# One fused cross-attention and FFN kernel: the FFN's buffers laid over attention's, its first rows prepared in the end of attention, and the projection spread over three heads

## The chip, the cores and the metric

The kernel runs on one core of a Trainium2 chip. The metric is the device time of one launch in microseconds (us); the median of three runs is given, with the lowest and the highest. A profile is one further execution taken by the hardware profiler; its times are that execution's own. Engines are called PE (matmul), DVE (vector), ACT (activation), POOL (GpSimd) and SP (the queue from which most DMAs are issued). Each engine works through its own program in order, and semaphores are what joins them.

## What is computed

The reference is one layer on 2048 tokens of 512 features: a layer norm, a quantised cross-attention over 2048 context tokens with 16 heads of 32, a projection and residual, then a second layer norm and a gated FFN in 8-bit floats.

```python
# attention, on y = layernorm(x):
q = fq_sym((y @ Wq + bq) * scale); k = fq_sym(ctx @ Wk + bk); v = fq_sym(ctx @ Wv + bv, over tokens)
p = softmax(q @ k.T)                      # per head, 2048 x 2048
p = round(p / (max(p) / 255)) * (max(p) / 255)
x1 = x + (p @ v) @ Wp + bp
# FFN, on z = layernorm(x1), every operand rounded to float8 e4m3:
gate = gelu(z @ w_gating[0]); up = z @ w_gating[1]     # 512 -> 2048
out = x1 + (gate * up) @ w_linear                      # 2048 -> 512
```

## The kernel before, in words

Three functions follow one another, each a block with its own program for every engine, and at the end of a block all engines meet. `projections` (L77) makes the keys `k3T`, values `vint` and integer queries. `attention` (L474) runs 16 tiles of 128 queries (t) by 16 heads (h), T = 16 t + h, 256 steps in all. `ffn` (L947) runs four chunks of 512 tokens (c) by 16 blocks of 128 hidden features (h).

In a step of attention PE makes four score matmuls of 512 keys each, three into `scores_most` (two buffers) and one into `scores_last` (one buffer). DVE goes over them twice (L815), first over 1536 and then over 512 keys: it copies the scores to `staged` (three buffers) and carries the row's minimum along. ACT makes the bias (L896) and the exponential (L912), which writes 8-bit probabilities into `prob`. SP transposes them by DMA (L582, L585). For two heads of each group of four the bytes travel in pairs to `wordsT`, and POOL takes them apart into `probT` (`split`, L634, two casts of 1.9 us a group). PE multiplies `probT` by the values (`pv`, L669), for a group of four heads in two halves, the first of which waits for both splits and both other transposes.

The order on each engine is written out by hand. On PE (L774 to L779) a step is the last score matmul of head h, then the three first ones of head h + 1, then that head's jobs (L730). The jobs of a tile t are, by head: 1 and 2 PV of the previous tile's third group, 3 query transposes, 4 and 5 PV of its fourth group, 6 reciprocal rows, 8 and 9 PV of t's first group, 10 query transposes, 12 and 13 PV of t's second group (`pv(NG * t + 1, ...)`, L764), 14 and 15 the projection of tile t - 1 (`project`, L697: four chunk products in fp32 and, behind the last, the residual). All of them use one PSUM bank, `misc`, so each waits until its predecessor's result has been copied out.

POOL's order in a tile (L647 to L660) is: `split` of group 0, repeat of the queries, the store of x1 of tile t - 2, rounding of weight piece 2t, `split` of group 1, the biased residual, `split` of group 2, rounding of weight piece 2t + 1, `split` of group 3. The 32 pieces are the FFN's weights, rounded to 8-bit floats and kept in DRAM (`wg_scratch`, `wl_scratch`). ACT makes their magnitudes (`weight_magnitudes`, L871) at heads 7 and 15, and `round_weights` (L619) waits for that.

The residual rows x1 go to DRAM tile by tile. In the end of attention SP reads the first twelve tiles back into `staged` (L592), DVE makes their means and variances (L857 to L859) and those of the last tile, and the engines meet. The FFN then loads x1 and its weights into buffers of its own (L1014 to L1022). For each tile DVE makes y, the normalised rows rounded to float8 (L1090), and casts it (L1094); PE transposes y (L1144), ACT copies it to `yT` (L1035). A block of the FFN is four gate and four up matmuls, ACT's copies and Gelu, DVE's product, ACT's magnitude, DVE's rounding (L1110, L1114), and four output matmuls (L1154) that follow four blocks later.

```python
for T in range(TILES):                 # PE, L774
    scores(T, 3)
    if T + 1 < TILES:
        for u in range(3):
            scores(T + 1, u)
    jobs(T // H, T % H)
```

## Time and profile before

| | |
|---|---|
| runs: median, lowest, highest | 1141.48, 1140.75, 1145.92 us |
| profiled execution: own time, span of the core | 1143.58, 1141.5 us |
| granted TensorE clock, mean | 0.837 |
| PE busy | 909.7 us (80%) |
| DVE busy | 963.8 us (84%) |
| ACT busy | 863.3 us (76%) |
| POOL busy | 592.7 us (52%) |

In rows of the timeline the first number is the start in us from the start of the span, the second how long it took, then engine, line, operation and tile, and in square brackets the idle time of the engine before it and who ended that. A row with "x3" joins three instructions that follow one another. "SPq" rows are DMAs as SP issues them. In rows of waits the numbers are us in total, times, and the longest.

### The profile page before, as it was taken

What the parts mean: (1) busy time and instruction counts of PE and PEld (TensorE: products, weight loads), DVE (VectorE), ACT (ScalarE), POOL (GpSimd) and SP (SyncE); (2) the same over time, 40 slices, a digit from 0 to 9 for tenths busy, and PEclk for the clock granted to TensorE, in tenths of its full rate; (3) what the DMA queues carried; (4) which work ended last, traced back from release to release, by engine and by line L of the source; (5) the groups of instructions that cost most, each with busy time, mean ns of one, the idle gap of its engine ahead of it and who ended that gap; (6) DMA issues with size and microseconds to landing.
All of it is one profiled execution on the core that took longest, in us unless ns stands there. A gap on an engine that the chain in (4) does not pass through costs nothing. (4 is left out here: it accounts for less than half of the span.)

```text
span 1141.5 us, 20522 instructions
## 1 busy us (share of the span) xinstructions
PE 909.7 (80%) x7267; PEld 402.7 (35%) x7284; DVE 963.8 (84%) x1608; ACT 863.3 (76%) x1273; POOL 592.7 (52%) x447
## 2 busy tenths in 40 slices
PE   7999997778788777778786787786878634999996
PEld 3444342233333333333333333333333222444442
DVE  4798897999999999999999999998999746676775
ACT  1111154999999998998999998998999705888886
POOL 1121170667877877877678778677786630000000
PEclk9999997677777777886887977867767877999998
DMA  8566523899999989999999999999999959000101
GB/s 266 124 155 155 123 73 92 144 178 179 182 170 194 185 163 199 173 183 185 182 184 182 186 185 183 162 197 154 189 175 167 182 171 334 35 3 36 38 31 44
DMA packets 471013, 175.15 MB, mean 153 GB/s; under 512 B 438656, under 2 KB 449408, under 8 KB 470912
## 3 DMA queue, kind: packets, MB, share of 16 engines
q1 hardware_dynamic: 461968, 148.94, 68.2%
q0 software_dynamic: 7936, 23.08, 6.7%
q10 hardware_dynamic: 1008, 1.84, 0.5%
q8 instruction: 58, 0.95, 0.4%
q14 instruction: 43, 0.35, 0.1%
HBM read 49.15 MB, written 15.60 MB: 57 GB/s over the span
## 5 line engine op out<-in xcount | busy, mean ns | idle before, releaser
L912 ACT ACTIVATE prob<-staged_scores,bias 128x2048 uint8<-128x2048 f32 (+1 forms) x256 | 513.0, 2004 | 50.0 <-DMA wordsT<-prob 29.2
L815 DVE CUSTOM_DVE_ANT_0 staged_scores<-scores_most,zero,stats 128x1536 f32<-128x1536 f32 x256 | 462.6, 1807 | 8.6 <-PE scores_most L726 8.2
L726 PE MATMUL scores_most<-k3T,q3T 96*128 96x512 bf16 x768 | 280.0, 486 | 4.7 <-ACTq L937 4.7
L641 POOL CAST probT<-wordsT 128x2048 uint16<-128x2048 uint8 x128 | 240.5, 1896 | 72.2 <-DMA wordsT<-prob 70.9
L815 DVE CUSTOM_DVE_ANT_0 staged_scores<-scores_last,zero,least 128x512 f32<-128x512 f32 x256 | 207.2, 809 | 45.8 <-PE scores_last L726 14.4
L726 PE MATMUL scores_last<-k3T,q3T 96*128 96x512 bf16 x256 | 123.7, 483 | 111.4 <-DVE floor L815 110.7
L680 PE MATMUL misc<-probT,vint 128*32 128x128 f16 x4096 | 108.9, 269 | 66.6 <-POOL probT L641 41.0
L680 PEld LDWEIGHTS misc<-probT,vint 128*32 128x32 f16 x4096 | 82.1, 120 | 145.2 <-issue 126.8
L726 PEld LDWEIGHTS scores_most<-k3T,q3T 96*128 96x128 bf16 x768 | 88.9, 116 | 110.2 <-issue 69.8
L622 POOL TENSOR_SCALAR w_sig<-w_sig 128x768 f32<-128x768 f32 x32 | 67.9, 2123 | 95.6 <-ACT w_sig L875 95.6
L726 PEld LDWEIGHTS scores_last<-k3T,q3T 96*128 96x128 bf16 x256 | 25.6, 100 | 185.1 <-DVE floor L815 164.9
L896 ACT ACTIVATE bias<-floor,log 128x1 f32<-128x1 f32 x256 | 72.5, 283 | 17.5 <-DVE floor L815 17.2
L1110 DVE SCALAR_TENSOR_TENSOR summed<-shifted,act_b 128x512 f32<-128x512 bf16 x64 | 44.2, 691 | 46.3 <-ACT shifted L1050 46.3
L251 ACT CAST krep<-kf 128x512 bf16<-128x512 f32 x16 | 9.9, 618 | 80.2 <-DVE kf L394 80.2
L223 POOL TENSOR_TENSOR kf<-kf,krep 128x512 f32<-128x512 f32 x16 | 18.5, 1158 | 100.2 <-ACT krep L251 100.2
L1175 PE MATMUL ps_gate<-yT,wg 128*128 128x512 bf16 x250 | 65.6, 382 | 1.9 <-ACT yT L1035 1.1
L1180 PE MATMUL ps_up<-yT,wg 128*128 128x512 bf16 x252 | 65.7, 381 | 0.2
L1154 PE MATMUL ps_out<-wl,hid 128*128 128x512 bf16 x249 | 64.0, 379 | 2.2 <-DVE hid L1114 1.8
L291 PE MATMUL ps_k<-Wkv,cols 128*128 128x512 f32 x128 | 59.8, 610 | 6.1 <-DMA cols<-in_ctx_columns_dram 5.9
L702 PE MATMUL misc<-Wp,attnT 128*128 128x512 f32 x128 | 61.6, 605 | 1.7 <-ACT attn L882 0.9
L627 POOL TENSOR_TENSOR w_out<-w_in,w_sig 128x768 bf16<-128x768 f32 x32 | 58.2, 1819 | 2.5
L624 POOL TENSOR_TENSOR w_in<-w_in,w_sig 128x768 f32<-128x768 f32 x32 | 58.1, 1816 | 2.7
(115 smaller groups left out, 1246.8 us busy)
## 6 DMA issues: line engine op xcount, KB each, us to landing
w_in<-in_L_ffn_w_gating_dram POOLq DMA_DIRECT2D x32, 256.0 KB, 3.1
x_in<-in_x_dram SPq DMA_DIRECT2D x16, 256.0 KB, 2.8
cols<-in_x_columns_dram SPq DMA_DIRECT2D x4, 1024.0 KB, 5.8
xres<-in_x_dram SPq DMA_DIRECT2D x16, 256.0 KB, 3.4
w_in<-in_L_ffn_w_linear_dram POOLq DMA_DIRECT2D x32, 128.0 KB, 3.2
wg_scratch<-w_out POOLq DMA_DIRECT2D x32, 128.0 KB, 2.2
x_scratch<-x POOLq DMA_DIRECT2D x16, 256.0 KB, 3.2
x1c<-x_scratch SPq DMA_DIRECT2D x4, 1024.0 KB, 10.5
```

The lines of the kernel that those rows point to most:

```text
L291: last = nc.tensor.matmul(out[:, :], cols[:, G % 2, c, (n % QUAD) * P:(n % QUAD + 1) * P], weights[:, c, start:start + D], start=(c == 0), ...
L622: nc.gpsimd.tensor_scalar(w_sig[:, :], w_sig[:, :], E4M3_LEAST, None, ALU.max).then_inc(s_wsig, 1)
L641: nc.gpsimd.tensor_copy(halves_out[:, G % GROUPS_KEPT, j, :, :, :], word_bytes[:, i % 2, :, :, :]).then_inc(s_split, 1)
L680: last = nc.tensor.matmul(pm[j * HD:(j + 1) * HD, 0:P], vint[:, kb, g * P + j * HD:g * P + (j + 1) * HD], probT[:, G % GROUPS_KEPT, j, kb, ...
L702: nc.tensor.matmul(pm[:, :], attnT[:, c, :], Wp[:, c, :], start=(c == 0), stop=False, skip_group_check=True)
L726: nc.tensor.matmul(out, q3T[0:PARTS * HD, h, :], k3T[0:PARTS * HD, h, u * BANK:(u + 1) * BANK], start=True, stop=True).then_inc(s_scores, 1)
L815: return nc.vector.tensor_tensor_reduce(staged[:, T % STAGES, u * BANK:(u + n) * BANK], scores, zero[:, :].broadcast_to([P, n * BANK]), st ...
L896: nc.scalar.activation(bias[:, T % 2:T % 2 + 1], floor[:, T % 2:T % 2 + 1], ACT.Identity, bias=log255[:, :]).then_inc(s_bias, 1)
L912: nc.scalar.activation(out, src, ACT.Exp, bias=bias[:, T % 2:T % 2 + 1], scale=-1.0, accum_out=sums[:, t % 2, h:h + 1]).then_inc(s_exp, 1)
L1154: last = nc.tensor.matmul(ps_o[a][:, :], hid[:, (c * HT + h) % HID_BUFFERS, a * P:(a + 1) * P], wl[:, h, :], start=(h == 0), stop=(h == HT ...
L1175: last = nc.tensor.matmul(ps_g[b][:, :], wg[:, 0, k, h * P:(h + 1) * P], yT[:, k, c * TC:(c + 1) * TC], start=(k == 0), stop=(k == DC - 1))
L1180: last = nc.tensor.matmul(ps_u[b][:, :], wg[:, 1, k, h * P:(h + 1) * P], yT[:, k, c * TC:(c + 1) * TC], start=(k == 0), stop=(k == DC - 1))
```

## The change

- The x1 buffer of the FFN (`x1c`), its standard deviations and three semaphore sets are made ahead of attention and given to both functions (`begun`). `staged` and the projection's weight `Wp` now lie inside `x1c`; the FFN's weights and `yT` lie inside `k3T` (`ffn_layout`), which is free when the last score matmul has run.
- SP, at attention's end, no longer reads 3 MB into `staged` in one DMA. It waits for the stores of twelve x1 tiles, for the last score and for all weight stores, reads x1 in three DMAs of four tiles into `x1c`, the first quarter of the FFN's weights, then transposes y of tiles 0 to 3 by DMA straight into `yT`, and then issues the other three quarters of the weights.
- DVE makes the statistics in three groups of four tiles. After the second group it normalises the last attention tile, makes y of tiles 0 to 3, and goes on with the third group. ACT takes their square root between its last jobs.
- In the last tile ACT's magnitudes move from head 15 to head 11 and POOL's last rounding moves ahead of the `split` of group 2.
- On PE, PV of the second group moves from heads 12 and 13 to 11 and 12 (ACT's copy from 13 to 12), and the projection from heads 14, 15 to 13, 14, 15 with one, two and one chunk products and the residual.
- In the FFN PE's transposes of y and ACT's copies are gone. y of tiles 4 to 15 is made by DVE one tile in each block from the second on, and transposed by DMA from SP.

```diff
 def attention(...):
+    x1c, std, rstd, _, s_w, s_x1c, s_y0 = begun
-        Wp = sb("Wp", [P, DC, D], FP32)
+        Wp = x1c[:, LATE:NT, :]
-        staged = sb("staged_scores", [P, STAGES, KEYS], FP32)
+        staged = x1c[:, 0:LATE, :].rearrange("p (s a) d -> p s (a d)", s=STAGES)
+        wg_s, wl_s, yT = ffn_layout(k3T)
...
                 sp.wait_ge(s_x1out, 16 * LATE)
-                sp.dma_start(staged[:, :, :].rearrange("p s (a d) -> p (s a) d", d=D),
-                             x1_d[0:LATE * P, :].rearrange("(a p) d -> p a d", p=P)).then_inc(s_again, 16)
+                sp.wait_ge(s_scores, 4 * TILES)
+                sp.wait_ge(s_wout, 32 * WN)
...
+                for c in range(LATE // FIRST_ROWS):
+                    x1_rows_in(c)
+                ffn_weights_in(0)
+                for t in range(FIRST_ROWS):
+                    sp.wait_ge(s_y16, t + 1)
+                    sp.dma_start_transpose(yT[:, :, t * P:(t + 1) * P], y16[t]).then_inc(s_y0, 16)
+                for i in range(1, W_PARTS):
+                    ffn_weights_in(i)
...
                     split(NG * t + 1)
                     if t > 0:
                         biased_residual(t - 1)
+                    if t + 1 == NT:
+                        round_weights(2 * t + 1)
                     split(NG * t + 2)
-                    round_weights(2 * t + 1)
+                    if t + 1 < NT:
+                        round_weights(2 * t + 1)
                     split(NG * t + 3)
...
-                    if t < NT and h in (12, 13):
-                        if h == 12 and t + 1 < NT:
+                    if t < NT and h in (11, 12):
+                        if h == 11 and t + 1 < NT:
                             pe.wait_ge(s_q3T, 2 * t + 3)
-                        if h == 12 and t + 1 == NT:
+                        if h == 11 and t + 1 == NT:
                             pe.wait_ge(s_attn, NG * t + 1)
-                        pv(NG * t + 1, h - 12)
-                    if t > 0 and h in (14, 15):
-                        if h == 14 and t < NT:
+                        pv(NG * t + 1, h - 11)
+                    if t > 0 and h == 13:
+                        if t < NT:
                             pe.wait_ge(s_attn, NG * t + 2)
-                        project(t - 1, 2 * h - 28)
-                        project(t - 1, 2 * h - 27)
+                        project(t - 1, 0)
+                    if t > 0 and h == 14:
+                        project(t - 1, 1)
+                        project(t - 1, 2)
+                    if t > 0 and h == 15:
+                        project(t - 1, 3)
...
+                late_stats(0)
+                dve.wait_ge(s_kept, NT - LATE - 1 + FIRST_ROWS)
+                nc.vector.tensor_scalar(x1_mv[:, 0:FIRST_ROWS, 1], x1_mv[:, 0:FIRST_ROWS, 1], EPS, None, ALU.add).then_inc(s_var, 1)
+                late_stats(1)
+                dve.wait_ge(s_std, 1)
+                nc.vector.reciprocal(rstd[:, 0:FIRST_ROWS], std[:, 0:FIRST_ROWS]).then_inc(s_rstd, 1)
                 normalise(NT - 1)
-                for i, t in enumerate(STATS_LATE):
-                    row_stats(NT - LATE - 1 + i, t)
-                    moments(NT - LATE - 1 + i, t)
+                dve.wait_ge(s_rstd, 1)
+                dve.wait_ge(s_wr, WN)
+                for t in range(FIRST_ROWS):
+                    nc.vector.tensor_scalar(y8[t], x1c[:, t, :], x1_mv[:, t, 0:1], rstd[:, t:t + 1],
+                                            ALU.subtract, ALU.mult, saturate=False).then_inc(s_y8, 1)
+                    if t > 0:
+                        dve.wait_ge(s_y8, t)
+                        nc.vector.tensor_copy(y16[t - 1], y8[t - 1]).then_inc(s_y16, 1)
...
+                late_stats(2)
                 row_stats(NT - 1, NT - 1)
...
-                for h in range(1, 6):
+                for h in range(1, 4):
+                    jobs(NT, h)
+                act.wait_ge(s_var, 1)
+                nc.scalar.activation(std[:, 0:FIRST_ROWS], x1_mv[:, 0:FIRST_ROWS, 1], ACT.Sqrt).then_inc(s_std, 1)
+                for h in range(4, 6):
                     jobs(NT, h)
...
 def ffn(...):
-                for c in range(NC):
-                    sp.dma_start(x1[:, c * TT:(c + 1) * TT, :], ...)
-                    if c == 0:
-                        weights(sp, 0)
-                for i in range(1, PIECES):
-                    weights(sp, i)
+                c = NC - 1
+                sp.dma_start(x1[:, c * TT:(c + 1) * TT, :],
+                             x1_d[c * TC:(c + 1) * TC, :].rearrange("(a p) d -> p a d", p=P)).then_inc(s_x1[c], 16)
+                for t in range(TT, NT):
+                    sp.wait_ge(s_y16, t + 1 - TT)
+                    sp.dma_start_transpose(yT[:, :, t * P:(t + 1) * P], y16[:, t - TT, :]).then_inc(s_yT[t // TT], 16)
...
-                        if first and h < NC - 2:
-                            layer_norm(h + 2)
+                        if first and 0 < h <= NT - TT:
+                            layer_norm(TT + h - 1)
```

## Rows read from the trace of the kernel before

**Rows 1.** Table of a stretch (attention): length, busy time of each engine, clock, DMA share.
```profile
core 0: us, PE busy (x) PEld busy (x) DVE busy (x) ACT busy (x) POOL busy (x), PEclk, DMA share, GB/s
189.90:913.30 723.40, 551.04 (x5859) 240.68 (x5857) 668.06 (x1058) 661.21 (x907) 533.35 (x390) 0.77 0.98 179
```

**Rows 2.** Waits between 189.8 and 913.5 us: who waited for whom.
```profile
PE misc L680 <- POOL probT L641: 33.5, 26, 2.7
...
DVE staged_scores L815 <- PE scores_last L726: 14.4, 22, 1.9
...
DVE staged_scores L815 <- PE scores_most L726: 8.2, 14, 2.7
```

**Rows 3.** Timeline of tile 14, from DVE's second pass of head 6 to head 12.
```profile
835.08 0.81 DVE L815 CUSTOM_DVE_ANT_0 staged_scores<-scores_last,zero,least 128x512 f32<-128x512 f32 x1
...
837.01 2.00 ACT L912 ACTIVATE prob<-staged_scores,bias 128x2048 uint16<-128x2048 f32 x1
...
839.01 0.83 ACT L875 ACTIVATE w_sig<-w_in 128x768 f32<-128x768 f32 x1
...
848.34 3.74 POOL L641 CAST probT<-wordsT 128x2048 uint16<-128x2048 uint8 x2
...
851.81 0.81 DVE L815 CUSTOM_DVE_ANT_0 staged_scores<-scores_last,zero,least 128x512 f32<-128x512 f32 x1
...
852.29 1.04 PE L680 MATMUL misc<-probT,vint 128*32 128x128 f16 x32 [1.26 <-POOL probT L641]
```

**Rows 4.** Timeline of tile 15, head 8: PE's PV half and DVE's next two passes.
```profile
889.35 1.05 PE L680 MATMUL misc<-probT,vint 128*32 128x128 f16 x32 [4.18 <-DMA probT<-prob]
...
890.97 0.81 DVE L815 CUSTOM_DVE_ANT_0 staged_scores<-scores_last,zero,least 128x512 f32<-128x512 f32 x1 [1.88 <-PE scores_last L726]
...
892.25 1.82 DVE L815 CUSTOM_DVE_ANT_0 staged_scores<-scores_most,zero,stats 128x1536 f32<-128x1536 f32 x1 [0.46 <-PE scores_most L726]
```

**Rows 5.** Timeline of tile 0, head 12: DVE's second pass and PE's PV half.
```profile
224.12 0.81 DVE L815 CUSTOM_DVE_ANT_0 staged_scores<-scores_last,zero,least 128x512 f32<-128x512 f32 x1
...
224.67 1.04 PE L680 MATMUL misc<-probT,vint 128*32 128x128 f16 x32 [1.32 <-POOL probT L641]
```

**Rows 6.** Timeline where tile 15 begins: two chunk products, DVE's second pass of head 0.
```profile
860.70 1.88 PE L702 MATMUL misc<-Wp,attnT 128*128 128x512 f32 x4
...
863.70 0.81 DVE L815 CUSTOM_DVE_ANT_0 staged_scores<-scores_last,zero,least 128x512 f32<-128x512 f32 x1 [0.89 <-PE scores_last L726]
```

**Rows 7.** Timeline of the joint between attention and FFN, and the second chunk's first gate.
```profile
911.34 2.00 ACT L912 ACTIVATE prob<-staged_scores,bias 128x2048 uint16<-128x2048 f32 x1
...
916.48 0.43 SPq L592 DMA_DIRECT2D staged_scores<-x_scratch  x1
...
924.45 0.37 ACT L882 ACTIVATE attn<-misc,vout 128x128 f32<-128x128 f32 x1 [8.99 <-PE misc L680]
...
929.95 0.69 DVE L805 BATCH_NORM_STATS2 bn<-staged_scores 128x6 f32<-128x512 f32 x1 [2.40 <-DMA staged_scores<-x_scratch]
...
942.42 0.69 DVE L805 BATCH_NORM_STATS2 bn<-x 128x6 f32<-128x512 f32 x1
...
943.83 0.38 SPq L1017 DMA_DIRECT2D x1c<-x_scratch  x1
...
955.21 1.49 PE L1175 MATMUL ps_gate<-yT,wg 128*128 128x512 bf16 x3 [1.15 <-ACT yT L1035]
...
965.79 1.28 SPq L1007 DMA_DIRECT2D wl<-wl_scratch  x1
...
1003.20 1.03 PE L1175 MATMUL ps_gate<-yT,wg 128*128 128x512 bf16 x4
```

**Rows 8.** Timeline of DVE in the FFN: two y in a row, and a block without y.
```profile
957.00 0.54 DVE L1090 TENSOR_SCALAR y<-x1c,x_mv,rstd 128x512 fp8e4<-128x512 f32 x1
...
957.91 0.54 DVE L1090 TENSOR_SCALAR y<-x1c,x_mv,rstd 128x512 fp8e4<-128x512 f32 x1
...
1112.13 0.69 DVE L1110 SCALAR_TENSOR_TENSOR summed<-shifted,act_b 128x512 f32<-128x512 bf16 x1 [0.69 <-ACT shifted L1050]
```

**Rows 9.** SP's transposes into `probT`: issue to landing, least, median, longest.
```profile
DMA to landing us min/median/max: 4.2/4.9/8.5
```

More of the change, by code:

```diff
@@ L74, in carry @@
     eng.sem_inc(passed, 1)
+W_PIECES = 2 * NT
+W_PARTS = 4
+FIRST_ROWS = BANK // P
 def projections(nc, x2, xT_d, cT_d, A_Wq, A_bq, A_Wkv, A_bkv, keep):
@@ L513, in attention @@
         w_sig = sb("w_sig", [P, WC], FP32)
+        y16 = [w_in[:, :].bitcast(BF16)[:, t * D:(t + 1) * D] for t in range(FIRST_ROWS - 1)] + [w_sig[:, :].bitcast(BF16)[:, 0:D]]
+        y8 = [w_sig[:, :].bitcast(FP8)[:, 2 * D + t * D:3 * D + t * D] for t in range(FIRST_ROWS)]
+        wg_s, wl_s, yT = ffn_layout(k3T)
         ps_most = [ctx.enter_context(nc.psum_tensor(f"scores_most{i}", [P, 3, BANK], FP32)) for i in range(2)]
@@ L986, in ffn @@
         ps_o = [pb(f"ps_out{i}") for i in range(TT)]
[L987 to L990 removed]
+        s_yT = [s_y0] + [sem(f"y_transposed{c}") for c in range(1, NC)]
         s_var, s_std, s_rstd, s_y8, s_y16 = (sem("variance_eps2"), sem("std2_done"), sem("rstd2_done"),
@@ L999, in ffn @@
         with nc.Block() as block:
-            def weights(sp, i):
-                w = F // PIECES
-                for a in range(2):
-                    sp.dma_start(wg[:, a, :, i * w:(i + 1) * w],
-                                 wg_d[a, :, i * w:(i + 1) * w].rearrange("(c p) f -> p c f", p=P)).then_inc(s_w[i], 16)
-                n = HT // PIECES
-                sp.dma_start(wl[:, n * i:n * (i + 1), :],
-                             wl_d[n * i * P:n * (i + 1) * P, :].rearrange("(c p) f -> p c f", p=P)).then_inc(s_w[i], 16)
             def store(sp, c):
@@ L1029, in _ @@
                 act.wait_ge(s_var, 1)
-                nc.scalar.activation(std[:, :], x1_mv[:, :, 1], ACT.Sqrt).then_inc(s_std, 1)
-                def y_columns(c):
-                    for t in range(c * TT, (c + 1) * TT):
-                        act.wait_ge(s_yT_ps, t + 1)
-                        nc.scalar.copy(yT[:, :, t * P:(t + 1) * P], y_ps[t % 4]).then_inc(s_yT, 1)
-                y_columns(0)
+                nc.scalar.activation(std[:, TT:NT], x1_mv[:, TT:NT, 1], ACT.Sqrt).then_inc(s_std, 1)
                 def outputs(c):
@@ L1065, in body @@
                         nc.scalar.activation(gelu[:, b, :], gate[:, b, :], ACT.Gelu_apprx_tanh).then_inc(s_gelu, 1)
-                        if first and h < NC - 1:
-                            y_columns(h + 1)
                         if h == LAG - 1 and not first:
@@ L1137, in _ @@
             def _(pe):
-                def y_transposes(c):
-                    for t in range(c * TT, (c + 1) * TT):
-                        pe.wait_ge(s_y16, t + 1)
-                        wait(pe, s_yT, t - 3)
-                        for k in range(DC):
-                            last = nc.tensor.transpose(y_ps[t % 4][:, k, :], y16[:, t % 2, k * P:(k + 1) * P], identb[:, :])
-                        last.then_inc(s_yT_ps, 1)
                 def linear(c, h):
-                    if c == 0 and h == 0:
-                        pe.wait_ge(s_yT, NT)
                     pe.wait_ge(s_hid, c * HT + h + 1)
@@ L1220, in build @@
         projections(nc, x2, A_xT, A_cT, A_Wq, A_bq, A_Wkv, A_bkv, keep)
-        attention(nc, x2, A_Wp, A_bp, A_wg, A_wl, x1_d, wg_d, wl_d, keep, x1_mv)
-      ffn(nc, x1_d, wg_d, wl_d, out2, x1_mv, identb)
+        begun = (
+            sb("x1c", [P, NT, D], FP32),
+            sb("std2", [P, NT], FP32),
+            sb("rstd2", [P, NT], FP32),
+            keep[0],
+            [ctx.enter_context(nc.semaphore(f"weights_in{i}")) for i in range(W_PARTS)],
+            [ctx.enter_context(nc.semaphore(f"x1_chunk_in{i}")) for i in range(T // BANK)],
+            ctx.enter_context(nc.semaphore("first_y_transposed")),
+        )
+        attention(nc, x2, A_Wp, A_bp, A_wg, A_wl, x1_d, wg_d, wl_d, keep, x1_mv, begun)
+        ffn(nc, x1_d, out2, x1_mv, identb, begun)
 _INS = ['x', 'x_columns', 'ctx_2048_columns', 'L0_xattn_Wq', 'L0_xattn_bq', 'L0_xattn_Wkv', 'L0_xattn_bkv', 'L0_xattn_Wp', 'L0_xattn_bp',
```

86 lines of the change are left out of this document (46 added, 40 removed).

## The prediction

> **What bounds the kernel now.** I read the table of stretches first, then the waits of each engine, then the order of time in one query tile, and last the joint between attention and FFN. In the table [rows 1] the reader is to see that attention holds 723.4 of 1141.5 us with DVE busy for 668.1 of them; 41.9 us then pass from the last exponential to the FFN's first matmul [rows 7]. The waits of attention [rows 2] show how tight DVE is: it idled only 14.4 + 8.2 = 22.6 us for PE's scores, while PE idled 33.5 us for POOL's `probT`. So DVE sets the pace, PE has idle time, and that idle time is harmless only where it stands.
>
> Tile 14 shows where it stands [rows 3]. ACT's magnitudes of a weight piece (head 7) end at 839.84 and release POOL; its three rounding operations and four DMA issues last until 848.34, its two splits until 852.08. PE has the scores of head 12 done, runs ahead through those of head 13, and only then, behind head 12, starts the PV of the second head group, at 852.29, having idled 1.26 us for the split. DVE's second pass of head 12 began at 851.81 without a wait. PE thus waits for a split whose end is set by ACT's head 7, and one head of lead hides it.
>
> **The change, part by part.** First, PV of group 1 moves one head earlier (11 and 12 for 12 and 13), with nothing moved on POOL that would bring the split earlier (only in tile 15 does POOL's order change). PE works in order. Behind the waiting PV now stand the last score matmul of head 12 and the three of head 13, for which DVE's two passes wait. What such a wait costs is shown by one that is in the trace, at head 8 of tile 15 [rows 4]: a PV half started at 889.35 after an idle time of 4.18, DVE's second pass behind it at 890.97, 1.62 us after the PV's start, and its next first pass came another 0.46 us late, as the three scores behind took longer than the pass. I apply this to each tile: PV start of before, plus 1.62, less the start of DVE's second pass of head 12. Tile 0 gives 224.67 + 1.62 - 224.12 = 2.17 us [rows 5], tile 14 gives 852.29 + 1.62 - 851.81 = 2.10 [rows 3]; these are the first and the last of fifteen, which lie between 1.6 and 3.1 with mean 2.26. The 0.46 comes with PE at its lower clock (the table has 0.77 granted over attention, so 1.2 and 2.4 GHz both occur); after the longer idle I count it in four of five tiles, 0.37. The stall gives ACT time to catch up, which brings the split earlier against DVE; on the other side ACT's own copy of that PV (now before the exponential of head 12) waits for it too. I take off 0.3. So 2.3 us a tile, 35 us over fifteen tiles. Bounds: with the score matmuls at the higher clock and the split 0.8 us earlier, 1.2 us (18 us); with 0.46 always and no catching up, 2.7 us (41 us). I take 35, as the row of the same wait has the dear form. In tile 15 ACT is late by itself, for a transpose that landed late; I carry 1.3 us there (0 to 3).
>
> Second, the projection goes from two and three chunk products (heads 14, 15) to one, two and two. Beside tile 15's first scores the second batch (two chunks 1.88 us, then x) stands ahead of a score that DVE then waits 0.89 us for [rows 6]; it is the last of fifteen such joints. Of DVE's 22.6 us, 8.3 lie there and 3.5 at heads 13 and 14, some 12 in all; the rest sits at heads 5, 6 and 9. I give back 9 (bounds 4 and 12). Attention: 35 + 1.3 - 9 = +27 us.
>
> Third, the joint. E is the end of the last exponential (913.3 before [rows 7]). Before: the 3 MB of early x1 rows are asked for at 916.48, DVE's first statistics wait for them until 929.95 (E + 16.6), thirteen tiles of 1.04 us end at 943.3, all engines meet, SP starts the FFN's loads at 943.83, and the first gate matmul runs at 955.21 (E + 41.9). After: the first 1 MB, asked for at the same E + 3.2, lands at about E + 9 (a third of 929.95 - 916.48 is 4.5, and the last transposes still run; 8 to 12). DVE: eight rows' statistics 8.3, add and reciprocal 0.8, `normalise` 0.7, four y at 0.92 [rows 8] 3.7: the fourth y stands at E + 22.5. Four more rows and the last one, 5.2, end at E + 27.7. A wait is added on ACT: its Sqrt waits for the first four variances until E + 13.4, and queued behind it stands the last `scaled`, for which PE's reciprocal rows and DVE's `normalise` wait. From that `scaled` (924.45) to the end of `normalise` (929.95 less the 2.40 idle) 3.1 us pass, so `normalise` could start at E + 16.1; DVE comes to it at E + 18.1, and the wait is covered with 2 us over. POOL's last split comes earlier too, as the last weight piece is rounded ahead of it; that gains nothing, since DVE and SP are later. SP is what ends last: behind the four y transposes (E + 23.5) it must issue nine weight DMAs before the engines can meet. Before, sixteen loads of 10.5 MB were issued from 943.83 to 967.07 [rows 7], paced by the data; nine of 4.7 MB are 10.4 us at that pace: E + 33.9. First gate matmul E + 34.5: 7.4 us gained. If SP were never held up, DVE would end it at E + 28.5 (13 us); if it were held until the data have landed, E + 37 (5 us).
>
> The y transposes: 4.9 us land 16 blocks of 128 x 128 for attention (8.5 at the longest) [rows 9], so four rows' 16 blocks take 5 to 8 us, done by E + 31 beside SP's issuing. With each of the four taking 8.5 us in series they would end at E + 54; I take the first, as 8.5 is the longest of 128. The Trainium skill speaks against this step (VectorE: DVE Perf Modes, The three transpose paths and Rules for kernel authors): it has a 128 x 128 block at 390 ns on TensorE and 1309 ns by DMA, and advises TensorE where PSUM will do. By that, 16 blocks in series are an estimated 21 us, the start would be E + 43.5 and the gain gone; no row here has blocks that slow.
>
> Fourth, the FFN's first chunk loses its transposes on PE and copies on ACT; its twelve remaining y go one to a block on DVE. There a block has 0.69 us of DVE idle before `summed` [rows 8], and y with its cast 0.92: 0.3 us over in twelve blocks, 3.6 us on a PE-paced 39 to 40. I take 43 for 48.0 (955.21 to 1003.20), 5 us gained (bounds 2 and 7). Joint and chunk: -12.4.
>
> Sum: +27 - 12.4 = +14.6. On the profiled execution (1143.58, span 1141.5) that is 1158.2; the median of the runs is 1141.48, 2.1 lower, so 1156.
>
> **The rivals.** (a) The split is ahead of PE. If ACT's lag behind DVE shrinks until ACT's head 7 comes some 2 us earlier against DVE, the wait falls away: some 0.3 us a tile stays (5 us), and 5 - 9 - 12.4 = -16.4 makes 1125. For it: ACT does wait on transposes it might no longer wait for. Against: POOL needs 12.2 us from the magnitudes to the end of its splits, and ACT's exponential of head 6 (837.01) starts only 1.1 us after DVE's second pass of that head ends (835.89) [rows 3], so there are not 2 us to shrink. (b) Half of that: 1.2 us a tile, 18 + 1 - 9 - 12.4 = -2, thus 1139 to 1143, no change. (c) The lower clock lasts past the stall: the chunk products of heads 13 to 15 then take twice their 0.94 us and, with the scores, outlast DVE's two passes of 1.82 and 0.81 us; another 1.5 us a tile, 22 us: 1178. Against: behind PV half 1 PE has work without a gap. (d) The joint gains nothing, as the weights' issue or the transposes hold the meeting of the engines as long as the loads did before: 1156 + 7 to 12, 1166. Its point is SP's last weight issue at E + 41.
>
> **How the numbers follow.** Forecast 0.62, with its own range 1147 to 1166; (a) 0.10, (b) 0.13, (c) 0.08, (d) 0.07. About 0.5% (5.7 us) is what a measurement here can tell from no change. (a) is faster; (b) and 0.03 of the forecast's low end are no change; the rest is slower: 0.10, 0.16, 0.74. The range 1138 to 1172 leaves out (a) and (c).
>
> **What would show it.** DVE's wait for `scores_last` rises from 14.4 to about 45 us and sits at head 12; PE's idle time before PV of group 1 grows from about 1 to 3 to 4 us a tile; the last exponential ends near 940 instead of 913.3; waits behind head 15 are gone; the first gate matmul comes 34 to 35 us after E and the second chunk 43 us after that. Wrong it is if DVE does not wait at head 12 (then the split comes earlier than I think), or if the start lies at E + 41 or at E + 29.

## The result, and the profile after

The changed kernel takes 1160.11 us (median of four runs, 1159.06 to 1161.1) beside 1143.7 for the kernel before in the same job (1140.75 to 1146.32): 1.0144 times as long, 95% interval 1.0111 to 1.0177. It is slower by 16.4 us. The two profiled executions, 1161.1 and 1143.58, differ by 17.8 in their spans, and the readings below are made on them.

The table of stretches over attention, columns as in [rows 1]:
```profile
core 0: us, PE busy (x) PEld busy (x) DVE busy (x) ACT busy (x) POOL busy (x), PEclk, DMA share, GB/s
190.58:938.96 748.38, 551.77 (x5859) 246.48 (x5857) 668.50 (x1058) 663.98 (x907) 537.96 (x394) 0.77 0.94 172
```
Attention is 25.0 us longer at the same work: DVE's busy time is what it was (668.1 before), so all of it is idle time. E, the end of the last exponential, went from 913.34 to 938.96. The waits of attention, which answer to [rows 2] (us in total, times, longest):
```profile
PE misc L724 <- POOL probT L682: 70.1, 29, 4.2
...
DVE x1c L863 <- PE scores_last L770: 37.1, 17, 3.5
PE misc L724 <- DMA probT<-prob: 21.2, 14, 5.2
...
DVE x1c L863 <- PE scores_most L770: 10.9, 19, 2.7
```
DVE's waits for scores are 48.0 us where they were 22.6, and that difference, 25.4, is the whole loss. By heads (summed over DVE's passes), the second pass of head 12 waits 34.8 us and the first of head 13 another 7.4; all other heads together have 5.8. One tile, number 12, shows the form (timeline, as [rows 3]):
```profile
770.43 0.83 ACT L943 ACTIVATE w_sig<-w_in 128x768 f32<-128x768 f32 x1
771.35 2.12 POOL L663 TENSOR_SCALAR w_sig<-w_sig 128x768 f32<-128x768 f32 x1 [1.47 <-ACT w_sig L943]
...
779.75 3.73 POOL L682 CAST probT<-wordsT 128x2048 uint16<-128x2048 uint8 x2
...
783.70 1.04 PE L724 MATMUL misc<-probT,vint 128*32 128x128 f16 x32 [4.08 <-POOL probT L682]
...
785.32 0.81 DVE L863 CUSTOM_DVE_ANT_0 x1c<-scores_last,zero,least 128x512 f32<-128x512 f32 x1 [2.38 <-PE scores_last L770]
...
786.60 1.82 DVE L863 CUSTOM_DVE_ANT_0 x1c<-scores_most,zero,stats 128x1536 f32<-128x1536 f32 x1 [0.46 <-PE scores_most L770]
```
POOL's widening (the two casts of a `split`, the CAST row) ends at 783.48, PV starts 0.2 us later after 4.08 us of idle, and DVE's second pass comes 1.62 us behind PV's start with 0.46 more on its next pass: to the hundredth the form of [rows 4].

The joint (timeline, as [rows 7]); E is the end of the first row:
```profile
936.96 2.00 ACT L980 ACTIVATE prob<-x1c,bias 128x2048 uint16<-128x2048 f32 x1
...
945.58 1.72 SPq L615 DMA_DIRECT2D x1c<-x_scratch  x3
...
951.69 0.69 DVE L853 BATCH_NORM_STATS2 bn<-x1c 128x6 f32<-128x512 f32 x1 [11.22 <-DMA x1c<-x_scratch]
...
965.68 1.26 SPq L632 DMA_TRANSPOSE k3T<-w_sig  x1
...
966.99 1.13 SPq L622 DMA_DIRECT2D k3T<-wg_scratch  x2
...
968.25 0.56 POOL L652 DMA_DIRECT2D x_scratch<-x  x1 [18.34 <-ACT x L958]
...
975.29 1.28 SPq L624 DMA_DIRECT2D k3T<-wl_scratch  x1
978.55 0.36 SPq L1074 DMA_DIRECT2D x1c<-x_scratch  x1
...
979.13 1.49 PE L1206 MATMUL ps_gate<-k3T 128*128 128x512 bf16 x3 [11.79 <-PEq L575]
...
1019.29 1.03 PE L1206 MATMUL ps_gate<-k3T 128*128 128x512 bf16 x4
```
The first gate matmul runs at E + 40.2 (before: E + 41.9), the second chunk's 40.2 us after it (before 48.0). From first gate to end of span it is 180.2 us, before 186.3. So +25.6 in attention, -1.7 in the joint, -6.1 in the FFN: +17.8.

### The profile page after: what moved, and what is told of

It reads as the page before. It is cut to its first block and busy times, and to the rows that moved or that the text cites. A ratio compares the mean times of both kernels' runs of the same rounds, so it can differ in the third digit from the quotient of the medians.

```text
span 1159.3 us, 20370 instructions
## 1 busy us (share of the span) xinstructions
PE 908.5 (78%) x7204; PEld 406.0 (35%) x7220; DVE 962.8 (83%) x1610; ACT 855.3 (74%) x1258; POOL 592.5 (51%) x447
## 5 line engine op out<-in xcount | busy, mean ns | idle before, releaser
L980 ACT ACTIVATE prob<-x1c,bias 128x2048 uint8<-128x2048 f32 (+1 forms) x256 | 513.0, 2004 | 37.5 <-DMA wordsT<-prob 19.9
L863 DVE CUSTOM_DVE_ANT_0 x1c<-scores_most,zero,stats 128x1536 f32<-128x1536 f32 x256 | 462.8, 1808 | 11.1 <-PE scores_most L770 10.9
L863 DVE CUSTOM_DVE_ANT_0 x1c<-scores_last,zero,least 128x512 f32<-128x512 f32 x256 | 207.3, 810 | 69.2 <-PE scores_last L770 37.1
L724 PE MATMUL misc<-probT,vint 128*32 128x128 f16 x4096 | 117.1, 283 | 101.3 <-POOL probT L682 70.1
L724 PEld LDWEIGHTS misc<-probT,vint 128*32 128x32 f16 x4096 | 88.4, 126 | 183.2 <-issue 170.9
L770 PEld LDWEIGHTS scores_last<-k3T,q3T 96*128 96x128 bf16 x256 | 25.6, 100 | 179.5 <-DVE floor L863 166.2
L964 ACT ACTIVATE bias<-floor,log 128x1 f32<-128x1 f32 x256 | 72.6, 283 | 18.0 <-DVE floor L863 17.8
L1206 PE MATMUL ps_gate<-k3T 128*128 128x512 bf16 x251 | 65.6, 382 | 13.1 <-PEq L575 11.8
L746 PE MATMUL misc<-x1c,attnT 128*128 128x512 f32 x128 | 65.8, 619 | 2.2 <-DVE attnT L843 2.2
L1185 PE MATMUL ps_out<-k3T,hid 128*128 128x512 bf16 x249 | 64.4, 379 | 3.4 <-DVE hid L1156 2.8
L1211 PE MATMUL ps_up<-k3T 128*128 128x512 bf16 x252 | 66.0, 383 | 0.2
L1099 ACT ACTIVATE shifted<-act_b 128x512 bf16<-128x512 bf16 x64 | 40.5, 632 | 25.7 <-DVE act_b L1167 25.7
```

The lines of the kernel that those rows point to most:

```text
L724: last = nc.tensor.matmul(pm[j * HD:(j + 1) * HD, 0:P], vint[:, kb, g * P + j * HD:g * P + (j + 1) * HD], probT[:, G % GROUPS_KEPT, j, kb, ...
L746: nc.tensor.matmul(pm[:, :], attnT[:, c, :], Wp[:, c, :], start=(c == 0), stop=False, skip_group_check=True)
L770: nc.tensor.matmul(out, q3T[0:PARTS * HD, h, :], k3T[0:PARTS * HD, h, u * BANK:(u + 1) * BANK], start=True, stop=True).then_inc(s_scores, 1)
L863: return nc.vector.tensor_tensor_reduce(staged[:, T % STAGES, u * BANK:(u + n) * BANK], scores, zero[:, :].broadcast_to([P, n * BANK]), st ...
L964: nc.scalar.activation(bias[:, T % 2:T % 2 + 1], floor[:, T % 2:T % 2 + 1], ACT.Identity, bias=log255[:, :]).then_inc(s_bias, 1)
L980: nc.scalar.activation(out, src, ACT.Exp, bias=bias[:, T % 2:T % 2 + 1], scale=-1.0, accum_out=sums[:, t % 2, h:h + 1]).then_inc(s_exp, 1)
```

## The experiments

The experiments were timed beside the kernel before, whose medians were 1142.2 to 1142.6 (the changed kernel beside 1143.7). Ratios to it, with 95% intervals:

| kernel | us, median (range) | ratio |
|---|---|---|
| changed | 1160.1 (1159.1 to 1161.1) | 1.0144 (1.0111 to 1.0177) |
| old order | 1132.2 (1130.2 to 1132.3) | 0.9909 (0.9893 to 0.9926) |
| widening first | 1142.1 (1134.6 to 1148.1) | 0.9986 (0.9959 to 1.0013) |
| late weights | 1155.3 (1154.4 to 1156.5) | 1.0119 (1.0102 to 1.0136) |
| last rounding late | 1157.9 (1155.6 to 1159.8) | 1.0135 (1.0114 to 1.0155) |
| magnitudes at head 6 | 1161.2 (1156.6 to 1169.0) | 1.0159 (1.0133 to 1.0185) |
| widening sooner | 1163.2 (1157.5 to 1165.8) | 1.0173 (1.0129 to 1.0218) |
| before with PV earlier | 1173.8 (1170.8 to 1176.4) | 1.0276 (1.0247 to 1.0305) |
| old order, both joint edits | 1127.3 (1126.3 to 1127.9) | 0.9859 (0.9833 to 0.9884) |
| weights moved behind | 1129.3 (1128.6 to 1132.0) | 0.9886 (0.9851 to 0.9922) |
| the same, magnitudes at head 6 | 1131.6 (1124.2 to 1135.9) | 0.9913 (0.9880 to 0.9946) |
| that, both joint edits | 1127.0 (1123.0 to 1131.6) | 0.9871 (0.9847 to 0.9895) |
| weights moved behind, both joint edits | 1125.0 (1119.6 to 1126.4) | 0.9830 (0.9804 to 0.9856) |

A profile is of one execution. That of the kernel with the magnitudes at head 6 is of its longest (1169.0), that of "the same, magnitudes at head 6" of its shortest (1124.2), so their waits go with these times and not with the medians. The expectations say TensorE for PE and ScalarE for ACT.

**Is it the order?** The order of before, put back in the changed kernel.
```diff
-                    if t < NT and h in (11, 12):
+                    if t < NT and h in (12, 13):
...
-                    if t > 0 and h == 13:
...
+                    if t > 0 and h in (14, 15):
...
-                    if t < NT and h == 12:
+                    if t < NT and h == 13:
                         scaled(t, 1)
```


> The changed kernel with TensorE's and ScalarE's order of before put back in attention: PV of group 1 at heads 12 and 13, its scaling at head 13, the projection's four blocks at heads 14 and 15. All else of the change stays. Theory (the order alone lengthens attention): the last exponential, 938.96 us into the profiled span after the change, comes back to within 3 us of the 913.34 of before, DVE's wait for `scores_last` at head 12 falls from 34.8 us to near 2, and the time is 1160.1 - 25.6 = 1134 (1131 to 1138), which is faster than before by the 7.8 us that the joint and FFN gained. Rival (the shared buffers, the x1 rows kept on the way or the last weight piece rounded earlier delay attention): the time stays above 1145 and the wait at head 12 is small all the same.

Measured 1132.2. Attention's stretch, and DVE's waits in it:
```profile
191.02:910.61 719.59, 539.77 (x5859) 242.10 (x5857) 667.52 (x1058) 662.32 (x908) 538.89 (x394) 0.79 0.98 179
```
```profile
DVE x1c L859 <- PE scores_last L770: 13.5, 18, 2.4
DVE x1c L859 <- PE scores_most L770: 5.2, 7, 2.7
```
The stretch is back at 719.6 us (723.4 before), and DVE's second pass of head 12 waits for nothing. The theory stands: the order alone cost attention its 25 us, and the buffers, the kept rows and the earlier last piece cost it nothing.

**Which of its two parts?** PV alone one head earlier, in the kernel before; the projection stays at heads 14 and 15.
```diff
-                    if t < NT and h in (12, 13):
+                    if t < NT and h in (11, 12):
...
-                    if t < NT and h == 13:
+                    if t < NT and h == 12:
                         scaled(t, 1)
```


> The kernel before with PV of group 1 (and its scaling) one head earlier, at heads 11 and 12, and the projection left as it was, two blocks at head 14 and two at head 15. Theory (two terms: the earlier PV stalls 40 us, and the projection over three heads gives back 15): the stall at heads 12 and 13 is there in full, DVE's other waits, about 22 us, stay, and the time is 1142.5 + 40 = 1182 (1176 to 1186). Rival (what gave back the 15 us is that head 13 is now free of PV, not how the four projection blocks are spread): DVE's waits behind head 13 fall to about 8 us here too and the time is 1165 to 1171, the whole loss that the change showed in attention.

Measured 1173.8, between the two. DVE's waits:
```profile
DVE staged_scores L815 <- PE scores_last L726: 39.6, 27, 2.7
DVE staged_scores L815 <- PE scores_most L726: 11.3, 20, 2.7
```
Of these 50.9 us, heads 12 and 13 have 37.5 and the other heads 13.4. Of the 22.6 of before, then, 9.2 goes merely because PV is out of the way earlier, and 7.6 (13.4 to 5.8) with the projection over three heads; but that spread also lengthens the stall, from 37.5 to 42.2. Net it is worth 2.9 us in waits, no more than the 3.5 by which two kernels with one and the same order in attention differ (18.7 in the old order, 22.2 with both joint edits added). By the medians it is some 7: 31.6 us are lost here, and 24.2 in attention with the spread (16.4, and the 7.8 gained behind attention). Both ideas were half right.

**Is the stall the late widening?** POOL widens ahead of rounding the piece.
```diff
-                    round_weights(2 * t)
                     split(NG * t + 1)
+                    round_weights(2 * t)
```


> The changed kernel with one edit: POOL widens group 1's halves (split of group 4t+1) ahead of rounding weight piece 2t, not behind it, so that the widening no longer waits for ScalarE's magnitudes at head 7. Theory (PV at heads 11 and 12 stalls on that widening, 40 us, while the projection over three heads gives back about 15): DVE's waits at heads 12 and 13 go from 34.8 + 7.4 us to under 5, the waits at the other heads stay at about 8 in all, attention ends 35 us earlier, and the time is 1122 to 1127. Rival (PE at head 11 or 12 has too much work whatever POOL does: two PV blocks beside the scores): the waits at head 12 stay above 20 us and the time is over 1140. Second rival (the rounding, now 2 us later, delays the widening of group 2 and DVE waits there instead): head 12 clears, another head's wait grows by 10 or more, time 1130 to 1140.

Measured 1142.1, 15 us above the theory's range. DVE's waits at heads 12 and 13 are gone (longest 0.46 us in the tiles up to 14; in tile 15 it waits 5.6 for ACT), but ACT now waits for weights:
```profile
ACT w_sig L943 <- DMA w_in<-in_L_ffn_w_linear_dram: 22.8, 8, 7.2
...
DVE x1c L863 <- PE scores_most L770: 10.3, 19, 2.7
DVE x1c L863 <- PE scores_last L770: 9.6, 12, 2.0
```
The widening was ready 5.4 us sooner, but the rounding came about 7 us later (it now waits for the transposes that the widening needs, and for the widening), and the next piece was loaded as much later. The first seven tiles last 43.1 to 44.7 us (45.9 to 47.6 in the changed kernel); from tile 7 on they last up to 48, where the magnitudes of head 15 wait for the piece. It is the second rival, in another place than named and 2 us above its range.

**The same, with less moved.** Magnitudes one head earlier; and in a second kernel also POOL's copy of query rows between the two widenings of group 0.
```diff
-                    if t < NT and h == 7:
+                    if t < NT and h == 6:
                         weight_magnitudes(2 * t)
```


> The changed kernel with one edit: ScalarE takes the magnitudes of weight piece 2t one head earlier (the job of head 6, not 7). POOL then need not wait 1.47 us for them ahead of its rounding, and the widening of group 1 behind it ends up to 1.47 us earlier. Theory (the stall at head 12 is the widening coming too late, so it shrinks by what the widening gains): DVE's wait for `scores_last` at head 12, 34.8 us in 15 tiles (2.3 a tile), falls by 1.2 to 1.5 us a tile, to 12 to 17 us in all; attention ends 18 to 24 us earlier and the time is 1160.1 - 21 = 1139 (1136 to 1143). Rival (the order on TensorE itself is too dense at heads 11 and 12): the wait stays above 30 us and the time above 1155. Second rival (as where the rounding was put behind the widening: a weight piece that has not landed holds ScalarE at its new place): waits of ScalarE for the weight piece, and 1143 to 1155.

> The changed kernel with two edits that bring POOL's widening of group 1 forward without changing its place behind the rounding: magnitudes of piece 2t at head 6, and POOL's copy of the next query rows put between the two widenings of group 0, where it waits 1.4 to 1.5 us for a transpose. The widening of group 1 should end 2.9 us earlier a tile, more than the 2.3 us that the stall lasts. Theory (the stall is this lateness and nothing else, and a sooner rounding also loads the next weight piece sooner): DVE's wait at head 12 goes to its base of about 2 us in all, other waits stay near 8, attention ends 32 to 38 us earlier than after the change and the time is 1122 to 1128, the sum that putting the widening first should have given. Rival (POOL's work, once the stall is gone, is late elsewhere, as in the kernel with the widening first): 1135 to 1145. Dose: the kernel with the magnitudes alone should lie about halfway between this and the changed one.

Measured 1161.2 and 1163.2: no gain at all. For the first that is the number of the rival that had PE's order too dense, but not its cause, since PE is idle there (4.4 us a tile ahead of PV); the second lies outside both of its ranges. The waits of attention in the kernel with the widening sooner show what took over:
```profile
PE misc L728 <- DMA probT<-prob: 74.4, 27, 5.2
...
DVE x1c L867 <- PE scores_last L774: 36.9, 15, 3.8
...
PE misc L728 <- POOL probT L684: 19.0, 16, 4.0
```
PV of group 1 needs two things: POOL's widening of heads 4 and 5, and the DMA transposes of heads 6 and 7. POOL is early now, and the last transpose is late. One tile of the kernel with the magnitudes at head 6 (timeline):
```profile
591.55 6.83 SPq L603 DMA_TRANSPOSE probT<-prob  x2
...
594.33 0.60 POOL L670 DMA_DIRECT2D wg_scratch<-w_out  x1 [0.30 <-POOL w_out L668]
...
595.99 0.54 POOL L658 DMA_DIRECT2D w_in<-in_L_ffn_w_linear_dram  x1
...
596.53 3.74 POOL L682 CAST probT<-wordsT 128x2048 uint16<-128x2048 uint8 x2
...
605.66 1.04 PE L724 MATMUL misc<-probT,vint 128*32 128x128 f16 x32 [7.09 <-DMA probT<-prob]
```
The four DMAs of a weight piece (576 KB) now go out from 594.33 on, ahead of the second of the two transposes (its issue begins at 594.82; in the changed kernel it is the transpose that is issued first, at 591.38 before 591.70 in tile 8), and PV, for which the widening was done at 600.27, waits 5.4 us more for that transpose. A new theory: the piece's traffic delays the transpose. The longest landing of a `probT` transpose is 12.5 us there, 7.1 in the changed kernel and 8.5 before it [rows 9].

**The traffic by itself.** The rounding stays ahead of the widening; only its stores and the next loads are issued behind it.
```diff
                     split(NG * t + 1)
+                    if t + 1 < NT:
+                        weights_moved(2 * t)
...
```
`weights_moved` holds the two stores and two loads, taken out of `round_weights` for the even pieces but the last.

> The changed kernel with one edit: POOL issues the two stores and the two loads of an even weight piece (four DMAs, 2.23 us of issue) behind the widening of group 1, not ahead of it; the rounding itself stays ahead. Background: taking the magnitudes earlier brought the widening forward and gained nothing; in its trace PV of group 1 waits 77.4 us for DMA transposes (21.2 in the changed kernel) and 21.6 us for the widening (70.1), that is, the last transpose of the group lands late while the weight piece's DMAs, now sooner, run beside it. Theory (two things must be ready for PV at head 11, the widening and the group's last transpose, and the weight piece's traffic delays the second): here the widening comes 2.2 us sooner and the traffic 3.8 us later, so both are ready; DVE's wait at head 12 (34.8 us) falls under 8, and the time is 1124 to 1134 (the slack: weight pieces loaded 3.8 us later may hold ScalarE at head 15 in some tiles, as with the widening first). Rival (the transposes land late by themselves or by SP's issue, whatever POOL moves): the wait at head 12 stays above 25 us and the time above 1150.

> The kernel with the magnitudes at head 6 (1161.2 us) with the same one edit: POOL issues the even piece's stores and loads behind the widening of group 1. Theory (weight traffic beside the group's last transpose): this edit alone turns that kernel's missing gain into one, since the widening is 3.7 us sooner than in the changed kernel and the traffic later than the transposes; TensorE's wait for DMA transposes ahead of PV falls from 77.4 to under 30 us, DVE's wait at head 12 from 45.8 to under 6, the time to 1122 to 1130. Rival (SP's issue of the transposes is late in itself): no more than 10 us below 1161.

Measured 1129.3, and 1131.6 with the magnitudes at head 6 as well (1.6 above its range). The waits of the first:
```profile
PE misc L731 <- POOL probT L687: 35.6, 22, 4.5
PE misc L731 <- DMA probT<-prob: 30.7, 21, 6.4
...
DVE x1c L870 <- PE scores_most L777: 8.1, 14, 2.6
DVE x1c L870 <- PE scores_last L777: 7.3, 8, 2.8
```
Set side by side over tiles 0 to 14 (means), with the end of the widening against the moment at which DVE could have begun its second pass of head 12 (its start less its wait). The last two columns are of the group's last transpose, that of head 7: how long after SP begins to issue it POOL issues the weight piece's first DMA (minus: before), and how long it takes from its issue to landing.

| kernel | widening ends | PV starts behind it | DVE waits at head 12 | piece's first DMA | transpose lands in |
|---|---|---|---|---|---|
| changed | +0.32 us | 0.31 | 2.22 a tile | +1.37 | 5.42 |
| magnitudes at head 6 | -1.46 | 2.85 | 3.01 | -0.27 | 8.28 |
| widening sooner | -2.31 | 2.95 | 2.27 | -0.84 | 7.82 |
| weights moved behind | -2.30 | 0.49 | 0.16 | +4.67 | 4.54 |
| that, magnitudes at head 6 | -3.86 | 1.75 | 0.23 | +3.05 | 4.52 |
| widening first | -5.11 | 2.82 | 0.14 | +8.27 | 4.44 |

The third and fourth rows settle it: the widening ends equally early in both, and they differ in when the weight piece's DMAs go out. In one DVE waits as long as ever, in the other not at all. The second and fifth rows differ in that one edit alone and say the same. SP does not issue the transpose later (it begins 1.6 to 2.3 us after the exponential of head 7 in all six); it lands some 3 us later where the piece goes out ahead of it. The Trainium skill (DMA: Bandwidth & Descriptors, Issuing engines are not separate DMA queues) has transfers issued from different engines run on the same sixteen DMA engines and interleave there; the two rows agree with it. What in the DMA engines holds the transpose up, bytes, packets or turns, no run here separates.

**The joint.** SP's last nine weight loads after the meeting of the engines; and, in another kernel, the last piece rounded at its old place, with the x1 loads no longer waiting for it.
```diff
-                for i in range(1, W_PARTS):
-                    ffn_weights_in(i)
...
             def _(sp):
+                for i in range(1, W_PARTS):
+                    weights_in(sp, i, wg, wl, wg_d, wl_d, s_w)
                 c = NC - 1
```


> The changed kernel with one edit: SP issues the last nine of the twelve FFN weight loads (quarters 1 to 3) after the engines have met between attention and FFN, ahead of the last x1 load; only quarter 0 comes in the end of attention. Theory (SP's nine issues, 966.99 to 976.57 us in the span, are what holds the meeting at 978.55 while DVE was done at 968.9): the meeting comes when the last x1 store has landed, 3 to 6.6 us after its issue at 968.25, the first gate matmul 4 to 7 us earlier, at E+33 to E+36 where E is the last exponential (E+40.2 now). If the late quarters are still in time for their gate blocks, 10 us and more after the first, the time is 1160.1 - 5 = 1155 (1153 to 1157). Rival (the meeting waits for the x1 store or for POOL, not for SP): first gate at E+38 or later and 1158 to 1161. Second rival (quarter 1 comes too late): first gate early, then a gap before the fifth gate block, and 1159 to 1163.

Measured 1155.3, the first gate matmul at E + 35.3 (E = 937.80):
```profile
972.53 0.92 SPq L490 DMA_DIRECT2D k3T<-wg_scratch  x2
...
973.10 1.48 PE L1207 MATMUL ps_gate<-k3T 128*128 128x512 bf16 x3 [7.53 <-PEq L585]
```
The gain is the one forecast, but SP's issuing is not what held the meeting. Without the weights beside it the last x1 store lands sooner; it goes out at 968.25 in the changed kernel, and here at
```profile
966.49 0.56 POOL L651 DMA_DIRECT2D x_scratch<-x  x1 [17.74 <-ACT x L957]
```
Issue to landing of that store, first in the changed kernel, then here (least, median, longest of one):
```profile
DMA to landing us min/median/max: 6.6/6.6/6.6
```
```profile
DMA to landing us min/median/max: 2.3/2.3/2.3
```
It lands at 974.83 and at 968.81, and the engines meet at 978.55 and at 972.53: 3.72 us after the landing both times. POOL waits for this landing before it goes to the meeting. The kernel with the old order, which has the joint as the change left it, tells the two apart (SP's last weight issue, and its first DMA behind the meeting):
```profile
947.49 1.28 SPq L624 DMA_DIRECT2D k3T<-wl_scratch  x1
949.47 0.62 SPq L1070 DMA_DIRECT2D x1c<-x_scratch  x1
```
SP is done at 948.77, 0.7 us ahead of the meeting, where it was 2.0 ahead in the changed kernel; the store landed at 945.75, again 3.72 ahead. The 3.72 recur in eleven of the twelve profiles with the new joint, while SP's last issue ends 0.7 to 2.2 us ahead in those that have it there. So the store ends last, as the rival had it, and the late weights gained because it lands 4.3 us sooner without them. The rival's number missed, as it did not count on that. What passes in the 3.72 us the trace does not show; they stay open.
```diff
-                    if t + 1 == NT:
-                        round_weights(2 * t + 1)
                     split(NG * t + 2)
-                    if t + 1 < NT:
-                        round_weights(2 * t + 1)
+                    round_weights(2 * t + 1)
```


> The changed kernel with POOL's rounding of the last weight piece put back behind the widening of group 62 (its place in every other tile); SP's wait for the stored weights is moved behind the x1 loads, so that these no longer wait for that piece. Theory (POOL's 5.9 us of rounding ahead of the widening of group 62 make SP's last transposes issue 3.8 us later after E than before, and with them the x1 loads at E+6.6 and DVE's first statistics at E+12.7): x1 loads issued at E+2 to E+4, first megabyte landed near E+9, DVE's joint work ends 3 to 4 us earlier after E, SP's weights follow, first gate near E+36 to E+37 and 1156 to 1157. Rival (what delays the x1 loads is the widening of group 63 or the last transposes themselves, not the rounding): x1 loads still at E+6 or later and no change in time (1159 to 1161). Second rival (the weights now wait for the later store and hold the meeting): x1 loads early, the first gate not.

Measured 1157.9; by time alone it is not told from the changed kernel (the intervals overlap). Its trace tells more:
```profile
944.99 1.63 SPq L614 DMA_DIRECT2D x1c<-x_scratch  x3
951.59 0.69 DVE L850 BATCH_NORM_STATS2 bn<-x1c 128x6 f32<-128x512 f32 x1 [9.81 <-DMA x1c<-x_scratch]
```
With E at 940.28 the x1 loads go out at E + 4.7 (changed: E + 6.6), statistics start at E + 11.3 (E + 12.7), the first gate is at E + 37.0 (E + 40.2). The earlier rounding explains half of what the loads are late; the cause of the rest stays open. Here alone SP ends last: the store lands at E + 32.3, SP's last issue ends at E + 36.0, and the meeting comes 0.4 us behind that.

**Together.**

> Three edits to the changed kernel together: TensorE's and ScalarE's order of before in attention (which gave 1132.2), the last nine weight loads after the engines meet (which gave 4.8 us off), POOL's rounding of the last piece at its old place (2.3 us off). Theory (three separate places, so they add): 1132.2 - 4.8 - 2.3 = 1125 (1122 to 1127), first gate at E+32 to E+34 where E is the last exponential. Rival (the two joint edits overlap, as one gains by starting DVE earlier and the other by ending SP earlier, and the last x1 store now holds both): first gate at E+35, 1127 to 1129.

Measured 1127.3 with the first gate at E + 34.5: the rival's time, 4.9 us off where 7.1 were summed. The store again sets the meeting; it lands at E + 30.2, with the late weights alone at E + 31.0. In the next two kernels, which have the same joint, it lands at E + 29.2 and E + 31.3, so one profile does not fix this place to better than 2 us, and that the two edits overlap is likely but not shown.

> Four edits to the changed kernel: magnitudes of an even piece at head 6, its stores and loads issued behind the widening of group 1 (these two gave 1131.6), the last nine weight loads after the engines meet, POOL's rounding of the last piece at its old place (these two together took 4.9 us off the kernel with the old order). Theory (attention and joint are separate places): 1131.6 - 4.9 = 1126.7 (1121 to 1129). Rival (the last tile's shorter stalls let the last weight piece be late, and it now holds the weight loads): 1129 to 1133.

> The same without the earlier magnitudes: an even piece's stores and loads issued behind the widening of group 1 (1129.3 alone), the last nine weight loads after the engines meet, POOL's rounding of the last piece at its old place (together 4.9 us). Theory: 1129.3 - 4.9 = 1124.4 (1122 to 1127), 1.5% below the kernel before, all that the change was laid out to save in attention and in the joint. Rival as for the kernel with the magnitudes at head 6: 1127 to 1131.

Measured 1127.0 and 1125.0; both sums held, and the second is faster than the kernel before by 1.7% and than the changed one by 35 us. DVE's waits in its attention:
```profile
DVE x1c L866 <- PE scores_last L773: 8.0, 8, 2.6
DVE x1c L866 <- PE scores_most L773: 8.0, 13, 2.7
```

## Why the prediction was right, and where it was not

The forecast, 1156 and slower, lies 4 us under the 1160.1 measured. Its sum of +14.6 stands against +17.8, and its terms missed by more than that, on both sides.

*The stall at head 12* was forecast at 2.3 us a tile, 35 in all, with 1.3 in tile 15, and came to 42.2. The working from [rows 3, 5] gave a mean of 2.26, and DVE waited 2.22 a tile at head 12; what was short is the rest. The 0.46 on the next pass, counted in four tiles of five, came in all sixteen, tile 15 had 1.5 for 1.3, and the 0.3 taken off because ACT would catch up was not to be had: POOL still waits 1.47 us for the magnitudes in most tiles, and the widening ends as late against DVE.

*The projection over three heads* was to give back 9 of DVE's 22.6 us; 16.8 went. Of them 11.9 lay where the prediction had found its 12 (8.2 at heads 15 and 0, 3.7 at heads 13 and 14), of which it took only 9; 4.9 lay at heads 5, 6 and 9, which it had left standing. Nor was the projection the whole cause: by the run with PV alone, 9.2 went because PV is out of the way earlier, 7.6 with the projection, and the spread made the stall 4.7 longer. So attention came out at +25.6 for the +27 forecast because two errors cancelled, which is luck.

*The joint* is the step that failed: 7.4 us forecast, 1.7 gained. The prediction had SP's weight issues end last and counted no time for the last x1 store; as the late weights and the old order showed, the engines meet 3.72 us after that store has landed. The store follows DVE's `normalise`, which the change puts behind the statistics of eight rows, and these came late: the x1 loads were put at the same E + 3.2 as before and went out at E + 6.6. "That gains nothing" of POOL's earlier last rounding was wrong in sign, as SP's last transposes wait for the widening that now follows the rounding. DVE's first statistics came 3.7 us later than forecast for it, and `normalise` ended at E + 21.6, not E + 18.8. The store went out 7.7 us behind that (5.5 in the kernel before) and landed after 6.6, beside the weights (2.3 before). That sums to E + 35.9 for the landing, E + 39.6 for the meeting and E + 40.2 for the gate. SP's own path was mis-sized as well: its four y transposes took 5.1 us to issue (961.83 to 966.94), so that the nine issues began at E + 28.0, not E + 23.5, and ended at E + 37.6, not E + 33.9.

*The y transposes* ran as read from [rows 9]. From the page, the issues of a row's four blocks (KB left out, median us to landing):
```profile
k3T<-w_in SPq DMA_TRANSPOSE x3, 2.5
k3T<-w_sig SPq DMA_TRANSPOSE x1, 2.5
```
The sixteen blocks stood 6.4 us after the first issue (961.83 to 965.68 + 2.5), inside the 5 to 8 forecast. By the per-block figure of the Trainium skill (VectorE: DVE Perf Modes, The three transpose paths) 16 blocks in series would have taken an estimated 21 us; the measurement decides.

*The FFN's first chunk* was forecast at 43 and took 40.2, 7.8 us gained for 5: the 3.6 us counted for y on DVE did not show. The other three chunks gave 1.7 back (140.0 us after 138.3), so that the FFN has -6.1 where -5 was summed. Why they are longer was not tried.

Of the rivals, (a) and (b) needed the widening to come sooner by itself, and it did not (+0.32 us against +0.45 in the kernel before). But the experiments add what neither the forecast nor they had. In the changed kernel the transpose of head 7 lands 1.6 us ahead of the moment at which DVE could begin (before: 1.7), so a widening that is sooner by itself has some 1.9 us to gain. The way that (a) took, ACT's head 7 coming sooner, moves the weight piece's traffic forward too, and then the same transpose lands 1.1 us behind that moment (magnitudes at head 6) or 0.4 (widening sooner), and nothing is gained. [Rows 4] had shown that PV can wait for a transpose of `probT`, not for POOL; the price was taken from that row and its releaser was not. (c), a lower clock that lasts, did not come: the granted clock over attention is 0.77 in both. (d), a joint that gains nothing, came nearer to the 1.7 us than the forecast did, but not as it was told: SP's last issue ended at E + 37.6, where (d) had E + 41. The start at E + 40.2 lies beside the E + 41 that the prediction named as a sign of being wrong.

## What to carry to other kernels

Before an instruction is moved earlier, list everything that it waits for and when each is ready, not only the one that a trace names as the last: taking that one away can make the next one late, here 2.27 us a tile in the place of 2.22. A background transfer can be what makes an input late without any wait naming it; moving four DMA issues behind one operation was worth 31 us here, and moving the computation that feeds them forward was worth nothing. And where engines meet, write down the last action of each of them with its price, the landing of its stores included.

## What the runs showed of the hardware

A DMA transpose of 128 x 2048 that lands in 4.9 us as a median took up to 12.5 where POOL began to issue 576 KB half a microsecond ahead of it, and a 256 KB store landed in 6.6 us beside nine weight loads and in 2.3 without them. The engines met 3.72 us after the landing of a store for which POOL waited, in eleven profiles of twelve; they met 0.4 us after SP's last issue where that came last, and in the kernel before 0.5 us after DVE's last instruction (943.33).
